# Computing each tap of a dilated adaptive convolution only where its shifted pixel lies in the image

### What is the reference?

```python
DILS = (1, 4, 8, 12); CI = 32
def dyn_branch(xd, w_cat, d):                     # xd: 4 x 32 x 32 x 32
    f = softmax(conv2d(xd, w_cat, dil=d, pad=d), axis=1)      # 9 filters for each pixel
    xp = pad(xd, ((0, 0), (0, 0), (d, d), (d, d)))
    out, k = zeros_like(xd), 0
    for i in range(3):
        for j in range(3):
            out += xp[:, :, i*d:i*d+H, j*d:j*d+W] * f[:, k:k+1]
            k += 1
    return out
xd = relu(group_norm(conv2d(x, w_scale1)))
outs = [dyn_branch(xd, w, d) for w, d in zip((w_cata, w_catb, w_catc, w_catd), DILS)]
y = relu(group_norm(conv2d(concatenate([xd] + outs, axis=1), w_scale2)))
```

### What was edited?

The padded planes go: `XD` and `XP` become dense 32 x 32 planes, and GpSimd's three memsets of them go. `reach` gives for each branch and tap the rectangle of output pixels whose shifted pixel is in the image, `seen` the rectangle that they read. Logits, spreads, products, sums and accumulations run over these rectangles:

- Logits: the taps go in the order `LOGIT_TAP`, the centre first (it covers the whole plane and starts the sum); the others write only their rectangle of the PSUM plane.
- Spreads and products: `pieces` cuts a tap's rectangle into two, or leaves one where it has at most 512 pixels; there are 68 in place of 72. Within a tap's buffer a product is stored densely, rectangle after rectangle. The taps of a branch are taken in a new order (`TAP`): centre first (kind `S`), the upper middle tap as `D`, a corner as `E`.
- Sums: GpSimd's 21 additions and VectorE's four add a dense rectangle into a rectangle of the sum plane (`region`, `compact`).
- Accumulations: on the rectangle of the centre (`S`), of the upper middle tap (`D`) or of the tap itself (`P`), each in two halves by rows.
- The order of TensorE's loop is kept, counted in pieces (`BEGIN`). GpSimd's constant copy no longer waits for the last logits.

Pixels of the 9 taps together (9216 in each branch before):

| | branch 0 | 1 | 2 | 3 |
|---|---|---|---|---|
| pixels | 8836 | 7744 | 6400 | 5184 |
| pieces | 18 | 18 | 18 | 14 |

In branch 1 a centre half has 512 pixels, an edge tap's 448, a corner's 392; in branch 2 they are 512, 384 and 288; in branch 3 512, 320 (an edge tap, in two pieces) and 400 (a corner, in one piece).

```diff
+        RX = sb("RX", [P, TT * (C + E) + P * 4 // 2])
+        XD = RX[:, 0:HW].rearrange("p (h w) -> p h w", w=WW)
+        XP = [RX[:, (2 + i) * HW // 2:(3 + i) * HW // 2].bitcast(F16).rearrange("p (h w) -> p h w", w=WW) for i in range(2)]
...
+        def reach(d, k, r0=0, r1=HH):
+            oy, ox = DILS[d] * (k // 3 - 1), DILS[d] * (k % 3 - 1)
+            return max(r0, -oy), min(r1, HH - oy), max(0, -ox), min(WW, WW - ox)
+        def seen(t, d, k, part_):
+            oy, ox = DILS[d] * (k // 3 - 1), DILS[d] * (k % 3 - 1)
+            a, b, c, e = part_
+            return t[:, a + oy:b + oy, c + ox:e + ox]
+        def pieces(d, k):
+            a, b, c, e = reach(d, k)
+            if (b - a) * (e - c) <= HALF:
+                return [(a, b, c, e)]
+            mid = (a + b + 1) // 2
+            return [(a, mid, c, e), (mid, b, c, e)]
...
         PLAN = ('SsDssEsss', 'SsDssEsss', 'SsDssEsss', 'SPsPsDsPE')
+        TAP = 3 * ((4, 3, 1, 5, 7, 0, 2, 6, 8),) + ((4, 3, 5, 7, 2, 1, 6, 8, 0),)
+        LOGIT_TAP = (4, 3, 5, 1, 7, 0, 2, 6, 8)
...
-            for t in (XD, XP[0], XP[1], WCB, W2B):
+            for t in (WCB, W2B):
...
-                        nc.gpsimd.tensor_tensor(SUM2[:, d % 2, :], SUM2[:, d % 2, :], product_buffer(n),
-                                                ALU.add).then_inc(ring_used, 1)
+                        k = TAP[d][n % KK]
+                        total = region(d, k)(SUM2[:, d % 2, :])
+                        nc.gpsimd.tensor_tensor(total, total, compact(product_buffer(n), d, k), ALU.add).then_inc(ring_used, 1)
...
-            pool.wait_ge(logit_done, ND)
+            pool.wait_ge(c16_in, 16)
...
+                    nc.vector.tensor_tensor(plane(buffer[:, done:done + size], e - c), seen(XD, d, tap, PIECES[g][1]),
+                                            plane(bank(FB_BANK[g % 3], size), e - c), ALU.mult).then_inc(prod_done, 1)
...
+                    total = plane(SUM1[:, d % 2, :])[:, a - top:b - top, c:e]
+                    nc.vector.tensor_tensor(total, total, compact(OWN, d, tap), ALU.add).then_inc(own_used, 1)
...
+                        last = nc.tensor.matmul(plane(PS[i * (P // 2):(i + 1) * (P // 2), h, :])[:, a - h * RH:b - h * RH, c:e],
+                                                WCB[:, k, d, :],
+                                                seen(t, d, k, part_), start=(tap == 0), stop=(tap == KK - 1))
...
+                nc.tensor.matmul(bank(FB_BANK[g % 3], (b - a) * (e - c)), k16_("sel")[0:8 * KK, tap * P:(tap + 1) * P],
+                                 plane(FT[0:8 * KK, d, :])[:, a:b, c:e], start=True, stop=True).then_inc(fb_done, 1)
...
+                a, b, c, e = reach(d, k, h * RH, (h + 1) * RH)
+                top = reach(d, k)[0]
+                nc.tensor.matmul(plane(bank(6 + h))[:, a - h * RH:b - h * RH, c:e], W2B[:, 1 + d, :],
+                                 compact(source, d, k)[:, a - top:b - top, :], start=False,
```

More of the change, by code:

```diff
@@ L310, in build, with region, compact @@
         PLAN = ('SsDssEsss', 'SsDssEsss', 'SsDssEsss', 'SPsPsDsPE')
+        TAP = 3 * ((4, 3, 1, 5, 7, 0, 2, 6, 8),) + ((4, 3, 5, 7, 2, 1, 6, 8, 0),)
+        LOGIT_TAP = (4, 3, 5, 1, 7, 0, 2, 6, 8)
+        CENTRE = KK // 2
         NPR = ND * KK
+        PIECES = [(n, part_) for n in range(NPR) for part_ in pieces(n // KK, TAP[n // KK][n % KK])]
+        NPIECES = len(PIECES)
+        BEGIN = [[m for m, _ in PIECES].index(n) for n in range(NPR)] + [NPIECES]
+        assert all(BEGIN[d * KK] == 2 * d * KK for d in range(ND))
+        def region(d, k):
+            a, b, c, e = reach(d, k)
+            return lambda v: plane(v)[:, a:b, c:e]
+        def compact(v, d, k):
+            a, b, c, e = reach(d, k)
+            return plane(v[:, 0:(b - a) * (e - c)], e - c)
         def of_kind(kinds, n):
@@ L853, in _ @@
                     dve.wait_ge(ring_used, of_kind("s", n) - 2)
[L854 to L862, removed]
+                if kind == "E" and of_kind("E", n):
+                    dve.wait_ge(own_used, of_kind("E", n))
+                tap, done = TAP[d][k], 0
+                for g in range(BEGIN[n], BEGIN[n + 1]):
+                    turn = g - 2 * KK * d - 2 * TOP
+                    if d + 1 < ND and turn in SOFTMAX_STEPS:
+                        softmax(d + 1, SOFTMAX_STEPS.index(turn))
+                    a, b, c, e = PIECES[g][1]
+                    size = (b - a) * (e - c)
+                    dve.wait_ge(fb_done, g + 1)
+                    nc.vector.tensor_tensor(plane(buffer[:, done:done + size], e - c), seen(XD, d, tap, PIECES[g][1]),
+                                            plane(bank(FB_BANK[g % 3], size), e - c), ALU.mult).then_inc(prod_done, 1)
+                    done += size
                 if kind == "E":
-                    dve.wait_ge(prod_done, 2 * n + 2)
-                    nc.vector.tensor_tensor(SUM1[:, d % 2, :], SUM1[:, d % 2, :], OWN, ALU.add).then_inc(own_used, 1)
+                    dve.wait_ge(prod_done, BEGIN[n + 1])
+                    (a, b, c, e), (top, _, _, _) = reach(d, tap), reach(d, SUMMED)
+                    total = plane(SUM1[:, d % 2, :])[:, a - top:b - top, c:e]
+                    nc.vector.tensor_tensor(total, total, compact(OWN, d, tap), ALU.add).then_inc(own_used, 1)
             for h in range(2):
@@ L1247, in spread @@
                     pe.wait_ge(prod_done, g - 2)
[L1248 to L1249 removed]
+                tap = TAP[d][k]
+                nc.tensor.matmul(bank(FB_BANK[g % 3], (b - a) * (e - c)), k16_("sel")[0:8 * KK, tap * P:(tap + 1) * P],
+                                 plane(FT[0:8 * KK, d, :])[:, a:b, c:e], start=True, stop=True).then_inc(fb_done, 1)
             def accumulate(d, what, h):
@@ L1268, in _ @@
             for h in range(2):
-                for tap in range(KK):
+                for tap, k in enumerate(LOGIT_TAP):
+                    part_ = a, b, c, e = reach(0, k, h * RH, (h + 1) * RH)
                     for i, t in enumerate(XP):
@@ L1272, in _ @@
                             pe.wait_ge(xl_done, 2 * h + i + 1)
-                        last = nc.tensor.matmul(PS[i * (P // 2):(i + 1) * (P // 2), h, :], WCB[:, tap, 0, :],
-                                                tap_view(t, DILS[0], tap, h * RH, RH), start=(tap == 0), stop=(tap == KK - 1))
+                        last = nc.tensor.matmul(plane(PS[i * (P // 2):(i + 1) * (P // 2), h, :])[:, a - h * RH:b - h * RH, c:e],
+                                                WCB[:, k, 0, :], seen(t, 0, k, part_), start=(tap == 0), stop=(tap == KK - 1))
                 last.then_inc(logit_done if h else upper_logit_done, 1)
@@ L1281, in _ @@
             for h in range(2):
-                last = nc.tensor.matmul(bank(6 + h), W2B[:, 0, :], tap_view(XD, 1, KK // 2, h * RH, RH),
+                last = nc.tensor.matmul(bank(6 + h), W2B[:, 0, :], XD[:, h * RH:(h + 1) * RH, :],
                                         start=True, stop=False)
```

56 lines of the change are left out of this document (23 added, 33 removed).

### Where does the old version spend its time?

The page is one execution under the profiler, slowest core; times in us unless marked ns, Lnnn a source line. Parts: engine busy times, 40 slices in busy tenths (PEclk is TensorE's granted clock), DMA queues, the critical chain, the costliest instruction groups (busy, mean ns, idle before and its releaser), DMA issues.

```text
span 344.3 us, 4697 instructions
## 1 busy us (share of the span) xinstructions
PE 290.1 (84%) x1475; PEld 204.3 (59%) x1475; DVE 180.4 (52%) x431; ACT 148.6 (43%) x352; POOL 201.7 (59%) x193
## 2 busy tenths in 40 slices
PE   3999979997999395737999999999999999993054
PEld 0235525352343185616898888888888888882032
DVE  3573597999894778588937111221112222312086
ACT  2562212121102668357756655554554454343082
POOL 9300269787880012077757777777777777775271
PEclk9999998995799989568999999999999999998555
DMA  7100000000000003538434555665666566631585
GB/s 299 63 0 3 0 2 0 0 2 0 0 0 4 0 0 123 185 113 285 154 108 149 182 176 173 201 208 179 177 210 198 177 182 203 198 116 38 207 350 190
DMA packets 13767, 41.79 MB, mean 121 GB/s; under 512 B 3120, under 2 KB 3120, under 8 KB 13744
## 3 DMA queue, kind: packets, MB, share of 16 engines
q1 hardware_dynamic: 8640, 29.52, 25.7%
q0 software_dynamic: 4096, 8.40, 8.1%
q10 hardware_dynamic: 1008, 3.59, 2.6%
HBM read 32.05 MB, written 9.44 MB: 121 GB/s over the span
## 4 chain that ended last, share of the span: by engine, by line
PE 68%; DVE 16%; ACT 6%; DMA 5%; issue 3%; POOL 1%; DVEq 0%; SPq 0%; POOLq 0%; ACTq 0%
PE PS L1398 20%; PE PS L1409 20%; PE PS L1262 6%; PE PS L1248 4%; PE PS L1209 4%; DVE PRF L860 3%; DMA X<-x 3%; PE PS L1326 2%; DVE PRF L1164 2%; PE PS L1365 2%; PE PS L1387 2%; PE PS L1420 2%; ACT SCR L658 2%; DMA SCR<-expert_rows 1%; PE PS L1189 1%
## 5 line engine op out<-in xcount | busy, mean ns | idle before, releaser
L693 ACT ACTIVATE MV<-PS,WE 128x256 f32<-128x256 f32 x156 | 61.1, 474 | 57.3 <-PE PS L1398 57.3
L517 POOL DMA_INDIRECT expert_rows<-RX,dsti x64 | 62.6, 978 | 22.1 <-issue 17.4
L1398 PE MATMUL PS<-SCR,WE 128*128 (+1 forms) x312 | 75.2, 385 | 0.0
L1409 PE MATMUL PS<-MV,WE 128*128 128x256 f32 x312 | 73.8, 379 | 0.0
L472 POOL TENSOR_TENSOR PRF<-PRF 128x1024 f32<-128x1024 f32 x21 | 49.5, 2361 | 41.3 <-DVE PRF L860 39.8
L1409 PEld LDWEIGHTS PS<-MV,WE 128*128 128x128 f32 x312 | 59.0, 190 | 7.7
L1398 PEld LDWEIGHTS PS<-SCR,WE 128*128 128x128 f32 x312 | 57.3, 194 | 6.7 <-issue 0.2
L510 POOL DMA_INDIRECT RX<-token_rows,dsti x46 | 45.1, 981 | 17.3 <-issue 17.3
L1124 DVE TENSOR_SCALAR PRF<-PS,WE 128x256 f32 x30 | 14.5, 484 | 69.3 <-PE PS L1409 68.8
L860 DVE TENSOR_TENSOR PRF<-RX,PS 128x512 f32<-128x512 f32 x66 | 41.8, 677 | 6.8 <-PE PS L1248 6.7
L1248 PE MATMUL PS<-FT,k 72*128 72x512 f16 x72 | 28.7, 427 | 4.0 <-DVE PRF L860 2.5
(11 more groups left out here) (245 smaller groups left out, 386.0 us busy)
## 6 DMA issues: line engine op xcount, KB each, us to landing
WE<-experts SPq DMA_DIRECT2D x39, 514.5 KB, 3.6
token_rows<-SCR SPq DMA_DIRECT2D x4, 512.0 KB, 4.3
SCR<-expert_rows SPq DMA_DIRECT2D x4, 512.0 KB, 8.1
SCR<-expert_rows ACTq DMA_DIRECT2D x4, 512.0 KB, 8.4
out<-PRF SPq DMA_DIRECT2D x8, 256.0 KB, 2.2
X<-x ACTq DMA_DIRECT2D x2, 512.0 KB, 6.2
X<-x SPq DMA_DIRECT2D x2, 512.0 KB, 8.2
first_token_rows<-SCR SPq DMA_DIRECT2D x2, 512.0 KB, 2.6
```

The lines of the kernel that those rows point to most:

```text
L517: nc.gpsimd.indirect_dma_start(yr, bass.IndirectOffsetOnAxis(ap=dsti[:, 1, q:q + 1].bitcast(U32), axis=0), YS[:, q % NR, :], None).then_in ...
L693: last = nc.scalar.activation(GF[:, j % 2, c * STEP:(c + 1) * STEP], first_layer(j, c), ACT.Gelu, bias=part(j, "b1")[:, c:c + 1])
L1398: last = nc.tensor.matmul(first_layer(j, c), part(j, "w1")[:, c * P:(c + 1) * P], columns, start=True, stop=True)
L1409: last = nc.tensor.matmul(second_layer(j), part(j, "w2")[:, c * C:(c + 1) * C], GF[:, j % 2, c * STEP:(c + 1) * STEP], start=(c == 0), sto ...
```

### How fast was the old version?

| | us |
|---|---|
| median of 3 runs | 347.11 |
| lowest and highest run | 343.85, 347.21 |
| profiled execution: span from its first to its last instruction | 344.3 |

### Did it help?

Faster: a run takes 3.5% less time than it did.

The changed kernel has a median of 333.49 us (4 runs, 329.45 to 334.27) against 346.31 us (the three runs above and a fourth, 343.85 to 347.21): 0.965 of the time before, 95% interval 0.9556 to 0.9743. Its profiled execution has a span of 331.2 us, where the one before had 344.3.

The account below looks back on a forecast made before the run. VectorE was taken to bound branches 0 to 2 and TensorE branch 3, with GpSimd bounding nothing. Terms of 12.7 us less 1.1 for the clock gave 11.6 off, forecast 335.0 us; own range 330.5 to 339.

Parts of the forecast that it names:

- the clock's price: TensorE's clock newly falling in branch 1 would cost 1.6 us; at two chances in three, 1.1 us was added.
- Memsets, 0: Start of the kernel: dropping GpSimd's three memsets (8.09 us) gains nothing, as the images' loading covers them.
- First logits, 0.85: From first logits to first product: fewer columns in the logits matmuls of branches 0 and 1 save 0.85 us.
- Branch 0, 0.75: Branch 0: fewer product columns, a shorter sum and addition, and less TensorE work towards the next branch save 0.75 us.
- Branch 1, 2.1: Branch 1: 1472 fewer product columns, a smaller sum and shorter additions ahead of it save 2.1 us.
- Branch 2, 5.0: Branch 2: 2816 fewer product columns, less standing of the softmax step and a shorter sum save 5.0 us.
- Branch 3, 4.0: Branch 3, counted on TensorE: smaller accumulations and spreads, with 2.1 us of waits, bring 16.35 to 12.3, saving 4.0 us.
- What comes behind: The work from the second statistics on should keep its 237.6 us.
- the rival that GpSimd becomes the bound: GpSimd's 21 additions, if dear per row, end too late in the branches: 359 us at 60 ns a row; chance 0.06.
- Rectangles in PSUM: TensorE's logits and accumulations slow down when writing broken runs in PSUM, taking 8 of the 11.6 us: 343 us; chance 0.08.
- Low clock in branch 3: TensorE stays at its low clock level through branch 3, doubling its 10.2 us of work: 344 us; chance 0.08.
- Products no cheaper: VectorE's products cost 0.60 us whatever their size, so branches 0 to 2 gain little: 340 us; chance 0.03.

Follow-up runs that it names:

- the second measurement: The changed kernel once more, unaltered, profiled again: 334.31 us, ratio 0.9741 to the kernel before.
- the runs with 13.35 and 13.13: Changed kernel with idle TensorE matmuls, at the start and in the branches (332.13 us) or at the start alone (330.72 us); the figures are branch 2's time.
- the fillers: Idle matmuls that nobody reads, added to the changed kernel to hold TensorE's clock up: 332.13 us; with GpSimd's additions at 1024 elements again, 341.61 us.

### Why was the prediction right, and where it was not?

The forecast of 335.0 came out at 333.49, and at 334.31 in the second measurement. Its five stretches sum to 12.5 in the first profile and 10.8 in the second, where 11.6 with the clock's price and 12.7 without it were forecast. Step by step:

- *Memsets, 0:* right; putting them back cost nothing. The earlier start by 1.44 was not forecast. The statistics over the images, 21 matmuls at the end of the loads, took 4.71 before and 3.08 after (three of them took 1.07 at 12.54 before and 0.60 at 12.19 after, though the rows give no lower granted clock there), and the profiles of the variants begin their logits between 22.66 and 23.73, that with the memsets too. The one profile of before is all there is on its side; whether its 24.60 is usual stays open.
- *First logits, 0.85:* 0.93, and 0.70 where they were undone.
- *Branch 0, 0.75:* 1.46 in one profile, and 0.74 longer than before in the next. The term was smaller than the scatter that the clock makes there, 15.5 to 17.9 with the same products, spreads and sums. The fall in branch 0 was taken as fixed ("in the sum already"); it is not.
- *Branch 1, 2.1:* 1.80. The *clock's* 1.1 was put there, and the low level came at 55.6 to 59.4, but the branch took the same 14.87 in the run that held the clock full. What the first profile lost to the low level lies in branches 0 and 2: 0.2 and 0.9 against that run, and there the forecast had the falls in its terms already. So the price was not paid where it was put. That the time fits as well as it does is in part luck: the start 1.44 earlier and the 0.82 more behind the convolution, neither of them forecast, are in it too.
- *Branch 2, 5.0:* 4.07 with a low clock as before, which is what the term meant, so 0.9 too much; 4.9 to 5.2 in the runs with 13.35 and 13.13, whose clock was higher. L866 fell by 1.36 (1.5 forecast).
- *Branch 3, 4.0:* 4.22, and the undone accumulations gave 2.9 of the 3.0 counted for them ((11.2 - 8.2) us). TensorE was busy 11.17 where 10.2 was counted, and idle 0.96 for 2.1; the two misses cancel.
- *What comes behind:* 237.6 was to stay; it was 238.4 here and 235.6 to 239.3 over all variants, nothing of which the change explains.

**The mis-sized step is the split between VectorE and GpSimd.** I counted 4.9 for the products' columns in branches 0 to 2 and 2.5 for shorter sums and additions (0.15, 0.3, 0.55 and 1.5). Undone by themselves, the products cost 2 to 3 and the additions 6.7, or 9.5 (10.6 by stretch) with the fillers. "GpSimd bounds nothing" was true of the kernel before, whose products took 0.60 each. Once they take 0.4 to 0.6, full additions hold up VectorE's steps and sums in branches 0 to 2 and TensorE at the end: the saving of VectorE reaches the end only because the additions shrink with the products. The sum came out near, since both were changed together.

The same step was too generous in the rival that GpSimd becomes the bound: its "10 us to spare" is not at the end but in the pauses in which GpSimd waits for the next branch's products. After the change:

```profile
64.66 11.53 POOL L503 TENSOR_TENSOR PRF<-PRF 128x784 f32<-128x784 f32 x6 [2.22 <-DVE PRF L893]
...
87.79 1.03 POOL L503 TENSOR_TENSOR PRF<-PRF 128x400 f32<-128x400 f32 x1 [0.88 <-DVE PRF L893]
```

The last addition ends at 88.82, less than 1 us before the last eight accumulations, which start at 89.65. A price of 17 ns a row, 10 us over the 596 rows, would not have been free, as the 12.2 us of the full additions were not. The rival failed on its price: the additions have none per row that shows.

The other rivals. *Rectangles in PSUM:* fell, by the 2.40 us for 2.71 above (runs of 28 f32 elements) and by the accumulations, where two of the `P` products are in runs of 20 and the fewer columns gave 2.9 of the 3.0 counted. The Trainium skill's sentence (PSUM — Partial Sum Buffer, Specifications) that access patterns which are not contiguous slow matmuls significantly is not borne out by these. *Low clock in branch 3:* did not happen in the changed kernel, but it did with full additions, through 9.0 us of the branch. The argument against it, 5 us without a break where the clock had risen after 3.8, does not carry: in the second profile TensorE worked some 13 us without a break at the low level. *Products no cheaper:* fell with 446 ns for 288 columns (a product of before reads 16 runs of 32, a half window, and not 32 as the prediction says).

The standing instructions are those that the Trainium skill describes (SBUF — State Buffer, "two separate sides"): VectorE and GpSimd share a port pair as an exclusive lock, and an instruction of VectorE with two SBUF inputs waits for one of GpSimd that reads SBUF and started first. The traces agree: the same softmax step takes 0.45 with next to no additions, up to 1.30 in the changed kernel and 2.62 behind a full addition.

### What carries over to other kernels?

Where three engines are nearly full, the prices of a change's parts don't add: undo each by itself, and expect the part that looked off the path to decide how much of the others arrives. Slack of an engine that works in bursts is to be read at its last burst before somebody waits for it, not as its idle time over the whole stretch. Runs of the changed kernel differ by 1.5% here (329.45 to 334.27), and a branch by 2 us where TensorE's clock differs, so read the stages and their granted clock before you credit an edit with 2 us.

### What did the runs show of the hardware?

The cost of the low level depends on where it lies: 7.3 us of it at 38.6 to 45.9 cost about 0.2 against the run that held the clock full, and some 13 us that reached nearly to the end of branch 0 cost 2.4. In the first case VectorE was busy 6.80 of the 7.30 us. In the second TensorE's turning, logits and spreads at the end, without idle time, kept the next branch waiting; that these are the chain is read from the trace, and no run tests it. It also fell with no long pause ahead of it: at 72.9 TensorE had been busy 11.49 of 13.50 us, and its longest wait there was 0.8 us. And it could stay low through some 13 us of work without a pause.
